# Row maxima in three rotating banks, mask and maximum in one VectorE instruction, and the causal mask of the scores as a TensorE product

**Profiler page.** The page is one execution under the profiler, slowest core; times in us unless marked ns, Lnnn a source line. Parts: engine busy times, 40 slices in busy tenths (PEclk is TensorE's granted clock), DMA queues, the critical chain, the costliest instruction groups (busy, mean ns, idle before and its releaser), DMA issues.

```text
span 2257.4 us, 37684 instructions
## 1 busy us (share of the span) xinstructions
PE 2143.5 (95%) x14592; PEld 1070.2 (47%) x14592; DVE 1524.1 (68%) x1848; ACT 949.4 (42%) x1646; POOL 1538.2 (68%) x1445
## 2 busy tenths in 40 slices
PE   7999999999999999999999999998899999999998
PEld 4555544444444444444444444443344444444444
DVE  5655767777777777777777775368867866555564
ACT  4333155555565555555555556323222221111211
POOL 4857699999999999999999999767740012333232
PEclk9999999999999999999999999999999999999999
DMA  7335213554355443554445543766549875333332
GB/s 207 100 96 127 67 49 85 102 91 72 91 99 103 80 85 87 99 95 80 91 93 99 89 77 76 106 181 193 154 126 321 271 266 181 132 107 107 107 107 94
DMA packets 295763, 270.50 MB, mean 120 GB/s; under 512 B 196540, under 2 KB 252342, under 8 KB 292512
## 3 DMA queue, kind: packets, MB, share of 16 engines
q1 hardware_dynamic: 283680, 225.81, 41.0%
q0 software_dynamic: 11904, 42.28, 7.5%
HBM read 177.09 MB, written 91.13 MB: 119 GB/s over the span
## 4 chain that ended last, share of the span: by engine, by line
PE 61%; DVE 21%; POOL 7%; issue 6%; ACT 3%; DMA 1%; SPq 0%; DVEq 0%; POOLq 0%; ACTq 0%
PE gu_ps L1137 16%; PE out_ps L1770 9%; PE qk_ps L717 8%; PE out_ps L1750 7%; DVE shift L1276 5%; PE dn_ps L1759 5%; PE mx_ps L1054 4%; PE dn_ps L1770 4%; DVE mx_ps L1271 3%; DVE stock L1304 2%; PE sc_ps L1078 2%; DVE stock L1311 2%; DVE stock L1315 2%; DVE shift L1279 2%; PE o_ps L1100 2%
## 5 line engine op out<-in xcount | busy, mean ns | idle before, releaser
L1137 PE MATMUL gu_ps<-xT,wg 128*128 128x512 f16 x4128 | 979.8, 379 | 17.3 <-DVE h L1349 9.7
L1415 POOL TENSOR_TENSOR room<-room 128x1152 f16<-128x1152 f32 x256 | 545.2, 2130 | 27.0 <-ACT room L1188 8.4
L1137 PEld LDWEIGHTS gu_ps<-xT,wg 128*128 128x128 f16 x4128 | 368.7, 97 | 402.0 <-DVE h L1349 13.2
L1188 ACT ACTIVATE room<-sc_ps 128x512 f32<-128x512 f32 (+3 forms) x768 | 348.8, 489 | 467.5 <-PE sc_ps L1078 466.7
L2117 POOL TENSOR_TENSOR xT<-arena,xT 128x1024 f16<-128x1024 f32 x40 | 85.1, 2128 | 410.9 <-ACT xT L1885 410.9
L1054 PE MATMUL mx_ps<-arena 96*128 96x512 f16 (+3 forms) x768 | 188.8, 327 | 71.6 <-DVE shift L1276 68.9
L1276 DVE TENSOR_REDUCE shift<-mx_ps 128x2 f16<-128x1024 f32 (+3 forms) x256 | 212.8, 831 | 8.8
L1276 DVE TENSOR_REDUCE part<-mx_ps 128x2 f16<-128x1024 f32 x128 | 157.0, 1227 | 87.7 <-PE mx_ps L1054 87.5
L1078 PE MATMUL sc_ps<-arena 97*128 97x512 f16 (+3 forms) x768 | 209.7, 327 | 5.3 <-ACT room L1188 4.0
L717 PE MATMUL qk_ps<-xT,w 128*128 128x512 f16 x960 | 212.5, 379 | 0.0
L142 POOL DMA_INDIRECT stock<-table_scratch,rows x176 | 180.8, 1027 | 40.0 <-issue 29.9
(11 more groups left out here) (152 smaller groups left out, 3090.7 us busy)
## 6 DMA issues: line engine op xcount, KB each, us to landing
hidden_scratch<-hT SPq DMA_DIRECT2D x84, 256.0 KB, 3.1
o_scratch<-room SPq DMA_DIRECT2D x64, 260.0 KB, 10.6
room<-o_scratch SPq DMA_DIRECT2D x16, 1040.0 KB, 7.0
hT_in<-hidden_scratch SPq DMA_DIRECT2D x11, 1344.0 KB, 7.6
arena<-q_scratch SPq DMA_DIRECT2D x48, 256.0 KB, 4.4
stock<-in_qw_d SPq DMA_DIRECT2D x42, 256.0 KB
down_scratch<-wd SPq DMA_DIRECT2D x42, 256.0 KB, 3.4
xin<-in_x SPq DMA_DIRECT2D x16, 512.0 KB, 4.4
```

The source lines that it names most:

```text
L1137: last = pe.matmul(to[:, :], wg[:, u, wp, s, cols], xT[:, xp, s, tokens], start=(s == 0 and k == 0), stop=(s == KT - 1 and k == 2))
L1188: act.activation(probs[:, r % 2, START[t] + c:START[t] + e], sc_ps[n % SC_BANKS][:, 0:e - c], ACT.Exp, scale=float(1.0 / np.sqrt(HD))).the ...
L1415: pool.tensor_tensor(p_lo[:, r % 2, c], probs[:, r % 2, c], p_hi[:, r % 2, c], ALU.subtract).then_inc(lo_done, 1)
```

**Old kernel.**

| | before |
|---|---|
| median of three runs | 2256.74 us (2256.45 to 2260.24) |
| profiled execution, time | 2259.14 us |
| profiled execution, span | 2257.4 us |
| TensorE busy | 2143.5 us (95%) |
| VectorE busy | 1524.1 us (68%) |
| ScalarE busy | 949.4 us (42%) |
| GpSimd busy | 1538.2 us (68%) |
| granted TensorE clock, mean | 0.998 |

**Computes.**

```python
xn = _layernorm(x)
# attention
scores = einsum('bqhd,bkhd->bhqk', q, k) / sqrt(32)
scores = scores + triu(full(-inf), k=1)
attn = softmax(scores)
s = einsum('bhqk,bkhd->bqhd', attn, v).reshape(...) @ wo
# feed-forward network, weights rebuilt from 4-bit codes
h = silu(xn @ w_gate) * (xn @ w_up)
g = silu(h @ w_down)
out = x + s * g
```

**Modification.** Three things change. The row maxima use three single banks in rotation, one matmul and one signal a head; a diagonal piece is masked and reduced by one `tensor_tensor_reduce`, any other by a reduction for one head. The causal mask of the scores is added on TensorE by one more matmul of 128 columns into the same bank (the stored mask block times an identity), and GpSimd's `affine_select` on the probabilities goes. On VectorE the maxima of slot 0 come ahead of the gating product, and the extraction of 4-bit codes (`dve_nibbles`) is issued two slots earlier than the rest of its rebuild.

```diff
-        mx_ps = bank("mx_ps", [P, 2, BANK], F32)
+        mx_ps = [bank(f"mx_ps{i}", [P, BANK], F32) for i in range(2)]
...
+        mx_ps.append(bank("mx_ps2", [P, BANK], F32))
...
 def pe_maxima(pe, m, r, k):
-            if n >= 1:
-                pe.wait_ge(mx_taken, n)
             for e in range(2):
-                last = pe.matmul(mx_ps[:, e, 0:end - first], qT[0:STACK, u, q + e, t * P:(t + 1) * P],
-                                 kT[0:STACK, u, first:end], start=True, stop=True)
-            last.then_inc(mx_ready, 1)
+                n = 2 * (NM * pair(m, r) + k) + e
+                if n >= MX_BANKS:
+                    pe.wait_ge(mx_taken, n - MX_BANKS + 1)
+                pe.matmul(mx_ps[n % MX_BANKS][:, 0:end - first], qT[0:STACK, u, q + e, t * P:(t + 1) * P],
+                          kT[0:STACK, u, first:end], start=True, stop=True).then_inc(mx_ready, 1)
...
 def scores(m, r, i):
-                                     qT[0:STACK + 1, u, q, c:e], start=True, stop=True)
+                                     qT[0:STACK + 1, u, q, c:e], start=True, stop=c != t * P)
+                    if c == t * P:
+                        last = pe.matmul(bank[:, 0:P], maskb[:, BANK - P:BANK], ident[:, :], start=False, stop=True)
                     last.then_inc(sc_ready, 1)
...
 def dve_maxima(dve, m, r, k):
-            dve.wait_ge(mx_ready, NM * n + k + 1)
-                dve.tensor_tensor(block, block, maskb[:, :].unsqueeze(1).to_broadcast([P, 2, P]), ALU.add
-                                  ).then_inc(masked, 1)
-                dve.wait_ge(masked, ST * n + sum(c0 == t0 * P // BANK for t0, c0 in MAXIMA[:k + 1]))
-            dve.tensor_reduce(to, banks[:, :, 0:width], AX_X, ALU.max, negate=True).then_inc(mx_taken, 1)
+            for e in range(2):
+                i = 2 * (NM * n + k) + e
+                dve.wait_ge(mx_ready, i + 1)
+                found = mx_ps[i % MX_BANKS][:, 0:width]
+                if width + c * BANK == (t + 1) * P:
+                    dve.tensor_tensor_reduce(found, found, maskb[:, BANK - width:BANK], -1.0, -MASKED, ALU.add, ALU.min,
+                                             shift[:, p, e, t:t + 1]).then_inc(mx_taken, 1)
+                else:
+                    dve.tensor_reduce(part[:, p, e, t - BANK // P:t - BANK // P + 1], found, AX_X, ALU.max, negate=True
+                                      ).then_inc(mx_taken, 1)
...
 def vector(dve, tail): ... def step(m, r):
                 for i in range(ST):
+                    if maxima_at(m, r, i):
+                        dve_maxima(dve, *maxima_at(m, r, i))
                     if i == 0:
                         gated(*at(m, r, -1, R))
-                    if maxima_at(m, r, i):
-                        dve_maxima(dve, *maxima_at(m, r, i))
                     for slot, kind, n, j, u, number in rounds(m, r):
-                        if slot == i:
+                        if i == slot - 2:
+                            dve_nibbles(dve, kind, n, j, number)
+                        if i == slot:
                             dve_rebuild(dve, kind, n, j, u, number)
...
 def low(m, r, n):
-                for t in tiles:
-                    first = [k for k, c in enumerate(SC) if c[0] == t][0]
-                    pool.wait_ge(exp_done, NC * head(m, r) + first + 1)
-                    block = probs[:, r % 2, START[t] + t * P:START[t] + (t + 1) * P]
-                    pool.affine_select(out=block, in_=block, pattern=[[1, P]], compare_op=ALU.is_ge, fill=0.0, base=0,
-                                       channel_multiplier=-1).then_inc(causal, 1)
-                pool.wait_ge(causal, 2 * (len(LOW) * head(m, r) + n + 1))
                 pool.wait_ge(exp_done, NC * head(m, r) + chunks_to(tiles[-1]))
```

More of the change, by code:

```diff
@@ L79, in wait_alone, with make_masks @@
     eng.sem_inc(seen, 1)
-def make_masks(pool, ident, identb, maskb, zeros_done, masks_done):
+def make_masks(pool, ident, maskb, zeros_done, masks_done):
     pool.memset(ident[:, :], 1.0)
-    pool.memset(identb[:, :], 1.0)
     pool.memset(maskb[:, :], 0.0).then_inc(zeros_done, 1)
@@ L89, in make_masks @@
                        fill=0.0, base=0, channel_multiplier=1)
-    pool.affine_select(out=identb[:, :], in_=identb[:, :], pattern=[[-1, P]], compare_op=ALU.is_equal,
-                       fill=0.0, base=0, channel_multiplier=1)
-    pool.affine_select(out=maskb[:, :], in_=maskb[:, :], pattern=[[-1, P]], compare_op=ALU.is_ge,
+    block = maskb[:, BANK - P:BANK]
+    pool.affine_select(out=block, in_=block, pattern=[[-1, P]], compare_op=ALU.is_ge,
                        fill=MASKED, base=0, channel_multiplier=1).then_inc(masks_done, 1)
@@ L152, in gather_down, with project_qkv @@
                             element_offset=n * ROW_D).then_inc(dn_gathered, 16)
-def project_qkv(nc, ctx, room_words, small, x, wq, wk, wv, rope, q_d, k_d, v_d, xT, ident, identb, maskb, qT, kT, qk_loaded, vn, v_loaded,
+def project_qkv(nc, ctx, room_words, small, x, wq, wk, wv, rope, q_d, k_d, v_d, xT, ident, maskb, qT, kT, qk_loaded, vn, v_loaded,
                 arena, lanes_in, scales_gu, zeros_gu, scales_d, zeros_d, g_idx_gu, lanes, rows, w_in, qw_gu, qw_d,
@@ L408, in gpsimd @@
             pool.memset(v[:, :, :, HD:VH], 1.0).then_inc(ones_set, 1)
-            make_masks(pool, ident, identb, maskb, zeros_done, masks_done)
+            make_masks(pool, ident, maskb, zeros_done, masks_done)
             def first_rows(k):
@@ L770, with attend_and_expand @@
 ALL_ROUNDS = round_number(FTILES - 1, "d", 1) + 1
-def attend_and_expand(nc, ctx, small, last_high, drained, q_d, k_d, v_d, o_d, identb, maskb, qT, kT, qk_loaded, vn, v_loaded, probs, p_lo, o, o_stored,
+def attend_and_expand(nc, ctx, small, last_high, drained, q_d, k_d, v_d, o_d, ident, maskb, qT, kT, qk_loaded, vn, v_loaded, probs, p_lo, o, o_stored,
                       qw_gu, qw_d, lanes, rows, xT, ht_d, wd_d, wo, w_in, w_loaded, w,
@@ L789, in attend_and_expand @@
     NM = len(MAXIMA)
+    MX_BANKS = 3
     WIDE = ST - 1
@@ L821, in attend_and_expand @@
         mx_ready = sem("mx_ready")
-        masked = sem("masked")
         mx_taken = sem("mx_taken")
@@ L828, in attend_and_expand @@
         exp_done = sem("exp_done")
-        causal = sem("causal")
         lo_done = sem("lo_done")
@@ L1044, in pe_maxima @@
         def pe_maxima(pe, m, r, k):
-            u, q, n = r // REP, r % REP, NM * pair(m, r) + k
+            u, q = r // REP, r % REP
             t, c = MAXIMA[k]
@@ L1264, in dve_maxima @@
             width = min((c + 1) * BANK, (t + 1) * P) - c * BANK
-            dve.wait_ge(mx_ready, NM * n + k + 1)
             if k == 0 and (not isinstance(m, int) or n >= 1):
                 dve.wait_ge(shift_turned, n)
-            banks = mx_ps
-            if width + c * BANK == (t + 1) * P:
-                to, block = shift[:, p, :, t], banks[:, :, width - P:width]
-                dve.tensor_tensor(block, block, maskb[:, :].unsqueeze(1).to_broadcast([P, 2, P]), ALU.add
-                                  ).then_inc(masked, 1)
-                dve.wait_ge(masked, ST * n + sum(c0 == t0 * P // BANK for t0, c0 in MAXIMA[:k + 1]))
-            else:
-                to = part[:, p, :, t - BANK // P]
-            dve.tensor_reduce(to, banks[:, :, 0:width], AX_X, ALU.max, negate=True).then_inc(mx_taken, 1)
+            for e in range(2):
[8 more added lines that the diff above has]
+                                      ).then_inc(mx_taken, 1)
             if k == NM - 1:
-                dve.wait_ge(mx_taken, NM * (n + 1))
+                dve.wait_ge(mx_taken, 2 * NM * (n + 1))
                 dve.tensor_tensor(shift[:, p, :, BANK // P:ST], shift[:, p, :, BANK // P:ST], part[:, p, :, :],
@@ L1285, in dve_maxima, with dve_nibbles @@
                               ).then_inc(shift_turned, 1)
+        def dve_nibbles(dve, kind, n, j, number):
+            wt = tile_width(j)
+            if kind == "g":
+                if n >= 2:
+                    return
+                if n == 0:
+                    dve.wait_ge(qw_loaded, 16 * (j + 1))
+                dve.tensor_scalar(nibs[:, n, :, 0:wt], qwg[:, :, 0:wt], 4 * n, 0x0F0F0F0F,
+                                  ALU.logical_shift_right, ALU.bitwise_and).then_inc(nibs_done, 1)
+            else:
+                dve.wait_ge(dn_loaded[n], 16 * (j + 1))
+                dve.wait_ge(wf_done, number)
+                dve.tensor_scalar(dif[0:wt, :].bitcast(U32), qwd[0:wt, n, :], lanes[0:wt, 1:2].bitcast(U32), 15,
+                                  ALU.logical_shift_right, ALU.bitwise_and).then_inc(nib_done, 1)
         def dve_rebuild(dve, kind, n, j, u, number):
@@ L1289, in dve_rebuild @@
             if kind == "g":
[L1290 to L1295, removed]
+                dve.wait_ge(nibs_done, 2 * j + min(n + 1, 2))
                 of_n = nibs[:, n % 2, :, 0:wt].bitcast(U8).rearrange("p h (f a b) -> p a b h f", a=2, b=2)[:, n // 2]
@@ L1307, in dve_rebuild @@
             else:
```

(12 more changed lines are left out.)

**Forecast.** The prediction took TensorE as the bound: 54 us of waits regained minus 30 us of mask products gives 24 us, and a little more from VectorE, so 2230 us, 1.2% faster, with a range of 2206 to 2256.

**Effect.** Change in run time: +0.21%.

| | before | after |
|---|---|---|
| median | 2258.28 us (2256.45 to 2260.24, 10 runs) | 2262.81 us (2258.58 to 2268.29, 10 runs) |
| ratio to before | | 1.0021, 95% interval 1.0011 to 1.0031 |
| span of the profiled execution | 2257.4 us | 2260.8 us |
| TensorE busy | 2143.5 us | 2165.7 us |
| VectorE busy | 1524.1 us | 1538.5 us |

The change makes the kernel 0.2% slower. These are the page's groups of the kernel after that answer to the earlier trace rows, with the product that ends each weight rebuild (L1326) and GpSimd's subtraction (L1416) added.

What follows compares the result with a forecast made beforehand.

Steps and rivals of the forecast that it cites:

- What bounds the stage: In the changed stage TensorE is the bound, busy 187 of 200 us; waits at the row maxima can return some 70 us.
- Three quarters of the waits go: At the row maxima, three banks and VectorE's new order regain 54 of TensorE's 71.6 us idle, between 43 and 64.
- VectorE's work shrinks: On VectorE, fused instructions (254 us) and one-head reductions (178 us) take together 432 us against 479.5 before.
- strongest counter-case: On VectorE the fused instruction runs at half rate, some 830 ns, adding 170 us: 2290 us; slower was given 0.16.
- GpSimd's relief counts for nothing, or helps VectorE a little: GpSimd loses 155.5 us of zeroing; no direct gain, as TensorE hardly waits for it, but VectorE may be held less.
- The mask products cost 30 us: On TensorE, 512 more matmuls of 128 columns cost 30 us at 59 ns each, or 41 us at 80 ns.
- The order of VectorE's program: On VectorE, codes taken earlier and maxima ahead of the gating product help regain the 54 us of TensorE's waits.

**Why the prediction was wrong.**

The prediction was 2230 us, 1.2% faster, from 54 us of TensorE's waits regained and 30 us of mask products paid. Measured was 2262.8 us, 0.2% slower than before. In the profiled runs TensorE's idle time fell by 18.8 us (113.9 to 95.1 over the whole span) and its busy time rose by 22.2 (2143.5 to 2165.7): the work came about as forecast, the regained waits did not. The main cause is that taking GpSimd's zeroing away lets its subtractions run back to back, and two in a row hold the product that ends VectorE's weight rebuild for 4.0 us just ahead of the row maxima that TensorE waits for. With the change as it is, and GpSimd made to wait for its own last subtraction before the next, the kernel took 2213.5 us: the whole loss and 45 us more came back, and TensorE's idle time at the maxima fell from 56.1 to 12.2 us.

- **What bounds the stage.** The prediction took TensorE as the bound and its waits at the row maxima as nearly all that it lacked. About the waits this is right (71.6 us idle there before). That nothing else was in the way is not. GpSimd, busy for 184 of 200 us, was a second limit close behind: with the new maxima alone, zeroing kept and no mask products, the kernel took 2256.9 us, and GpSimd's share of the chain of work that ended last rose from 7% to 34%.
- **Three quarters of the waits go.** From the third bank and the new order on VectorE the prediction expected 54 of the 71.6 us back. This step failed. TensorE's idle time at the maxima fell by 15.5 us (to 56.1). The waits did become fewer, 31 instead of 64, but the ones left are long, up to 2.8 us, and sit where a pair of heads ends; 15 of them, 41.1 us, stand behind a last product of a rebuild that took 4.0 us.
- **VectorE's work shrinks.** The size of the instructions was about right: 514 ns for the fused mask and maximum (496 forecast), 686 ns for the reduction of one head (695 forecast), so the prediction's strongest counter-case, a fused instruction at half the element rate (830 ns), is refuted. A second instruction of 142 ns that reads the result was not foreseen; it starts together with the next fused one. Yet VectorE's busy time rose from 1524.1 to 1538.5 us, because instructions that the change hardly touches were held.
- **GpSimd's relief counts for nothing, or helps VectorE a little.** The prediction gave the 155.5 us of zeroing taken off GpSimd no price. This is the step that turned the sign: the relief cost. The mean of the rebuild's last product rose from 913 to 1302 ns, and the extraction of 4-bit codes and a minimum over eight elements a partition grew too, from 1039 to 2537 ns and from 1468 to 2183 ns in the stage. With the zeroing put back as dead work beside the mask products, that product fell to 861 ns, but then GpSimd was late and the kernel took 2257.4 us. In the kernel before, with only the zeroing replaced by mask products, the kernel took 2355.2 us, 97 us more, at a granted clock of 0.981.
- **The mask products cost 30 us.** As work on TensorE this was a little high: with the zeroing kept, its busy time was 2165.2 us with the mask products and 2140.8 without them, 24 us for 512. As a term of the sum it does not hold: without them the changed kernel took 2262.5 us instead of 2262.8, with waits at the maxima 9.7 us longer and a granted clock of 0.985 instead of 0.997, and beside the zeroing they added 0.5 us. That the waits and the price were added as if independent is the second fault of the sum.
- **The order of VectorE's program.** Extracting the 4-bit codes two slots earlier neither gave nor cost much: with the extraction back in its rebuild the kernel took 2266.2 us, and the hold moved from the extraction to the product.

That it is the subtractions in a row, and not a mere shift in time, is borne out by the rebuild's product between 240 and 1480 us in all the kernels. Where the zeroing is kept, its longest takes 1.64 us (before) or 2.48 us (with the new maxima). In the four kernels without the zeroing 15 to 30 of them take about 4 us each. With GpSimd's waits, and still no zeroing, the longest is 2.48 us again. In that run TensorE's idle time fell by 63.3 us against the kernel before (113.9 to 50.6) and its busy time rose by 16.5, so the forecast sum, with the waits in fact regained, would have been too small and not too large. By the timelines of that stretch, a VectorE instruction of the rebuild, or that minimum, was held past a second subtraction at 54 of the 89 places of the changed kernel where it waited and two followed each other without a gap, and at none of 77 with a gap in the run with GpSimd's waits. So not every pair without a gap holds VectorE, and what decides it is not shown.

**What to carry to other kernels.**

Before work is taken off an engine that is not the bottleneck, ask what it was separating: here the zeroing, and GpSimd's wait for it, stood between its subtractions, and without them VectorE waited for two in a row. When two engines hold each other's instructions, look for one instruction of unchanged shape with widely different durations (0.69 and 4.01 us) and lay the other engine's timeline beside it; one wait that keeps the long instructions apart may be worth more than the work saved. A wait at one engine can be regained only down to the next limit, so name that one (GpSimd at 184 of 200 us) before counting the wait as gain.

**What the runs showed of the hardware that was not expected.**

A VectorE product of 512 elements that takes 0.69 us elsewhere took 4.01 us while GpSimd ran a subtraction of 1.17 and one of 2.11 us without a gap: VectorE did not get in between. With a gap of 0.08 us between two subtractions it did, and GpSimd's then took 2.43 us instead of 2.11. It is not so with every pair without a gap. In the kernel after, a VectorE subtraction that began at 916.91 us, behind one of GpSimd's, ended at 918.74, while GpSimd's next one, 918.15 to 919.75, took 1.60 us instead of 1.16: there VectorE got in. An extraction with one input in SBUF and a constant, 0.28 us at its shortest in the stage, was held as well, with a mean of 2.54 us. The fused mask and maximum shows up as two instructions, one of 514 ns on average and one of 142 ns that reads the result.
